# Moving a mixture-of-experts router from VectorE to GpSimd, and two batches' first statistics to the start

## The chip, the cores and the metric

One core of one Trainium2 chip runs the kernel. The metric is the device time of an execution in microseconds (us), as the median of several runs. The engines have the short names of the profile: PE is TensorE, DVE is VectorE, ACT is ScalarE, POOL is GpSimd, SP is SyncE, which only issues DMAs. Each has its own instruction queue, executed in order, and they are held together by semaphores.

## The reference

A transformer layer on x of 4 batches, 512 tokens, 128 channels:

```
x = x + attention(layernorm(x))       # 16 heads of 8, v = k, softmax over 512 keys
x = x + moe(layernorm(x))
# moe: gate = softmax(x @ w_gate.T) over 8 experts; the two best per token
# y_e = gelu(x @ W1[e] + b1[e]) @ W2[e] + b2[e]; out = sum of gate_e * y_e over the two
```

The reference evaluates every expert for every token. The kernel evaluates only the two chosen ones: it sorts the tokens into blocks of 128 that share an expert.

## The kernel before, in words

**Order.** Everything is written out by hand, one program per engine; `between` (L1041) says which small job of VectorE stands behind which maximum. Attention goes batch by batch (b = 0 to 3), each in 16 slots. In one slot TensorE computes four score tiles SM (128x512, L1206) for the row maxima, two pairs of score tiles ST for the exponentials (L1241), a transposition or other job in the bank MISC, and the value products AV (L1253). VectorE takes the four row maxima (L855) of the next heads; SM has two buffers, so the third score tile of a slot waits for the first's maximum. ScalarE takes the exponentials (L753). Between them stand the first normalization of a later batch, and the second normalization and the routing of the batch before.

**First normalization.** `first_stats` and `ln_aggregate` on VectorE (L809 to L817), a power on GpSimd (`inv_sqrt`, L455 and L456), the application on ScalarE (L635). Batch 0 has it at the very start; batch 1 in slot 0 of batch 0, batch 2 in slot 6 of batch 0, batch 3 in slot 6 of batch 1.

**Routing of batch b,** done in batch b+1 (for batch 3, in the first blocks of the expert stage):
- slot 8: the eight best logits and their indices (`top_values`, `top_experts`) on VectorE;
- slot 9: `name_top`, `choose` (L900 to L912): the indices as floats, and a 0/1 matrix `chosen`, from which TensorE ranks the tokens in slot 10 (L1334 to L1338);
- slots 11 and 12: `count_new`, `add_up`, `open_blocks`, `place_experts`, `place` (L924 to L968): how many blocks each expert gets, and each token's row `pos`;
- on GpSimd: `scatter_all` (L528), eight indirect DMAs by `pos`, and behind them the additions `add_out` (L462) of the running batch;
- behind batches 1 and 3: `compare_ends`, `name_blocks` (L973 to L983): the expert of each of 23 blocks. All but the indices was on VectorE.

**Expert stage.** 46 blocks v, 23 for batches 0 and 1 (f = 0) and 23 for batches 2 and 3. For block v TensorE multiplies up (L1307 to L1309), VectorE adds the bias (L1007), ScalarE applies gelu (L665), and two blocks later TensorE multiplies down (L1325). Four blocks are a group gq. When a group is done, ScalarE's `take_y` (L673) copies it from PSUM into one of three buffers ysb, and GpSimd's `send_results` (L538) scatters it by four indirect DMAs. `take_y` of group gq waits until group gq-3 has been sent, and it stands in ScalarE's queue between two gelus:

```
def take_y(gq):
    act.wait_ge(down_done, group_first(gq) + group_len(gq))
    if gq >= 3:
        act.wait_ge(y_sent[(gq - 3) // NQ][gq % 3], ring_sent(gq - 3))
```

GpSimd's own queue at the end is: `add_out(3, 3)`, `inv_sqrt(3, 1)`, `rest_x2(3)`, `scatter_all(3)`, then `send_results` for all twelve groups. SyncE loads the sorted rows of group 6 (the first of f = 1) when all scatters of batches 2 and 3 have landed (`load_slots`, L369).

**link.** On one engine, an operation that reads what the one ahead of it has written waits for it through a semaphore (`link`); two that don't depend on each other follow without one.

Of the kernel before, what the change touches and what calls it, by code (L numbers as in the profile page):

```python
# [7 lines left out]
ALU = mybir.AluOpType  # L8
# [7 lines left out]
P = 128  # L16
# [4 lines left out]
def preln_attention_moe(nc, x, wq, bq, wk, bk, w_gate, W1, b1, W2, b2, out):  # L21
# [23 lines left out]
    with ExitStack() as ctx:  # L45
# [38 lines left out]
        ve = sb("ve", [P, 2, T], F32)  # L84
        rstd = sb("rstd", [P, 2, T], F32)
        minus = sb("minus", [P, 2, T], F32)
        shift = sb("shift", [P, 2, T], F32)
# [30 lines left out]
        pickd = sb("pickd", [P, 2, T, E], F32)  # L118
        chosen = sb("chosen", [P, T, E], F16)
# [6 lines left out]
        pos_f = sb("pos_f", [P, 2, T], F32)  # L126
# [50 lines left out]
        s_grid = sem("s_grid")  # L177
# [35 lines left out]
        x2lo_done = sem("x2lo_done")  # L213
        chosen_done = sem("chosen_done")
# [28 lines left out]
        WARM = 9  # L243
        W_SLOTS = (0, 1, 2, 7, 8, 9, 12, 13)
# [88 lines left out]
        def _(sp):  # L333
# [5 lines left out]
            sp.dma_start(w1[:, :, :], W1.rearrange("e d h -> d e h")).then_inc(s_wf[0], 16)  # L339
            sp.dma_start(rows[0:E, :], w_gate).then_inc(s_rows, 16)  # L340
            sp.dma_start(rows[E:NROW, :], b1.rearrange("e (c h) -> (e c) h", h=P)).then_inc(s_rows, 16)
            for b in (1, 2):
                sp.dma_start(xt[:, b, :, :], x[b].rearrange("(t p) c -> p t c", p=P)).then_inc(x_in[b], 16)
            sp.dma_start(w2[:, :, :].rearrange("p e (c d) -> p e c d", c=HC),
# [94 lines left out]
        def _(pool):  # L439
# [7 lines left out]
            def inv_sqrt(b, ln):  # L447

                pool.wait_ge(ln_ve[ln], b + 1)
                if b == 0 and ln == 0:  # L450
                    pool.tensor_tensor(rstd[:, ln, :], ve[:, ln, :], neg_half[:, :], ALU.pow).then_inc(ln_rstd[ln], 1)
                    return
                if b >= 1:
                    pool.wait_ge(ln_done[ln], T * b)
                link(pool.tensor_tensor(rstd[:, ln, :], ve[:, ln, :], neg_half[:, :], ALU.pow))  # L455
                pool.tensor_tensor(shift[:, ln, :], minus[:, ln, :], rstd[:, ln, :], ALU.mult).then_inc(ln_rstd[ln], 1)  # L456
# [15 lines left out]
            pool.memset(kTm[:, 0, :, :, :], 0.0).then_inc(s_kTm, 1)  # L472
# [6 lines left out]
            pool.iota(blk_i[:, :, :], pattern=[[1, NB], [0, E]], base=0, channel_multiplier=0).then_inc(s_grid, 1)  # L479
# [12 lines left out]
            pool.memset(kTm[:, 1, :, :, :], 0.0).then_inc(s_kTm, 1)  # L492

            def lo_part(b, n):

                pool.wait_ge(aug_hi, 5 * b + 2 * n + 1)
                qb = q_aug[:, b % 2, :, :, :]
                dst, hi, c0 = [(k_aug[:, :, :, 16:24], k_aug[:, :, :, 0:8], C), (qb[:, :, :, 8:16], qb[:, :, :, 0:8], 0)][n]
# [944 lines left out]
```

## Time and profile before

| | |
|---|---|
| median of 3 runs | 385.55 us (384.42 to 386.39) |
| the profiled execution's own time | 384.67 us |
| its span, first to last instruction | 382.9 us |
| mean granted clock of PE | 0.949 of full speed |
| PE, DVE, ACT, POOL busy | 325.4, 260.8, 245.5, 138.8 us |
| start to 30 us | loads, batch 0's projections and first maxima |
| 30 to 273 us | attention, four batches |
| 273 to 362 us | the 46 expert blocks |
| 362 to 383 us | the last results sent, gathered and stored |

Every share of busy time is an average over these four stages, which have different limits, so each part of the change has to be read in the stage where it stands. Where a row shows idle time in brackets, that is the idle time of the engine just before the instruction, with the name of what ended it.

### The profile page before, as it was taken

The page shows a single profiled execution, that of the slowest core. Times are in us where ns is not written, and L with a number is a line of the kernel's source. Part 1 is how long each engine was busy: PE and PEld are TensorE (multiplying, and loading weights), DVE is VectorE, ACT ScalarE, POOL GpSimd, SP SyncE. Part 2 cuts the span into 40 slices and gives each one's busy share as a digit, 9 for nine tenths or more (in the row PEclk, how much of TensorE's full clock was granted, in tenths as well). Part 3 has the DMA queues.
Part 4 walks back from the last instruction along what each step waited for, and adds up shares of the span by engine and source line. Part 5 has one row for each costly group of instructions (what it writes and reads, how often), then busy time and mean ns, then how long its engine had stood idle before and what let it go on. Part 6 is the DMA issues. An engine that isn't in the chain of part 4 may idle for free.

```text
span 382.9 us, 7406 instructions
## 1 busy us (share of the span) xinstructions
PE 325.4 (85%) x2476; PEld 169.1 (44%) x2476; DVE 260.8 (68%) x665; ACT 245.5 (64%) x340; POOL 138.8 (36%) x154
## 2 busy tenths in 40 slices
PE   5777889799988989998898989999989999999800
PEld 2502323222322423342333322323579999999800
DVE  5496789577778789786689988785347644448204
ACT  1406868989859886657886566868857656555400
POOL 4993203212015105402200711103621777775550
PEclk9657999999999999999999999999999999999955
DMA  4989201100010100000110151000143778788114
GB/s 126 335 215 202 50 0 30 27 2 0 0 30 0 41 18 30 28 1 2 27 29 0 51 174 56 2 0 16 48 150 124 240 250 257 237 258 298 63 46 159
DMA packets 32839, 34.67 MB, mean 91 GB/s; under 512 B 3098, under 2 KB 23618, under 8 KB 32804
## 3 DMA queue, kind: packets, MB, share of 16 engines
q1 hardware_dynamic: 30308, 29.06, 26.1%
q0 software_dynamic: 2496, 5.15, 4.1%
q8 instruction: 21, 0.34, 0.4%
q14 instruction: 14, 0.11, 0.1%
HBM read 10.69 MB, written 9.25 MB: 52 GB/s over the span
## 4 chain that ended last, share of the span: by engine, by line
PE 54%; DVE 24%; ACT 9%; issue 6%; DMA 3%; POOL 1%; SPq 0%; POOLq 0%; DVEq 0%; ACTq 0%
DVE q_aug L855 14%; PE AV L1253 11%; PE ST L1325 10%; PE SM L1206 9%; PE ST L1241 7%; ACT probs L753 3%; PE ST L1307 3%; PE ST L1308 2%; PE ST L1309 2%; DVE q_aug L862 2%; DMA bqk<-L_attn_bk 2%; ACT xn L635 2%; ACT qT L641 2%; DVE stats L809 2%; PE MISC L1261 2%
## 5 line engine op out<-in xcount | busy, mean ns | idle before, releaser
L855 DVE TENSOR_REDUCE q_aug<-SM 128x1 f16<-128x512 f32 x240 | 153.5, 688 | 45.2 <-PE SM L1206 44.2
L753 ACT ACTIVATE probs<-ST 128x1024 f32<-128x1024 f32 x128 | 125.7, 1024 | 39.2 <-PE ST L1241 38.9
L1206 PE MATMUL SM<-kTm,qT 128*128 128x512 f16 x240 | 84.0, 388 | 14.9 <-DVE q_aug L855 9.7
L1241 PE MATMUL ST<-qT,kTm 128*128 128x512 f16 x256 | 76.2, 383 | 5.0 <-ACT qT L641 4.9
L1253 PE MATMUL AV<-probs,v_aug 128*32 128x512 f32 x512 | 68.2, 605 | 2.1 <-ACT avs L745 2.0
L1206 PEld LDWEIGHTS SM<-kTm,qT 128*128 128x128 f16 x240 | 19.8, 97 | 95.8 <-DVE q_aug L855 86.0
L528 POOL DMA_INDIRECT xs<-x2s,pos x32 | 31.5, 986 | 83.8 <-DVE pos L968 75.3
L1007 DVE TENSOR_TENSOR w<-ST,wblk 128x512 f32<-128x512 f32 x46 | 31.7, 691 | 37.5 <-PE ST L1309 34.9
L538 POOL DMA_INDIRECT yt<-w,dest x46 | 44.7, 972 | 20.1 <-issue 12.8
L665 ACT ACTIVATE w<-w 128x512 f32<-128x512 f32 x46 | 29.0, 630 | 35.0 <-DVE w L1007 32.2
L1325 PE MATMUL ST<-w 128*128 x368 | 50.9, 282 | 0.0
L1325 PEld LDWEIGHTS ST<-w 128*128 128x128 f32 x368 | 44.7, 192 | 0.1
L1241 PEld LDWEIGHTS ST<-qT,kTm 128*128 128x128 f16 x256 | 23.9, 98 | 33.0 <-issue 9.8
L1307 PE MATMUL ST<-xgT,wblk 128*128 128x128 f16 x184 | 33.2, 219 | 0.9 <-issue 0.5
L1309 PE MATMUL ST<-xgT,wblk 128*128 128x128 f16 x184 | 33.2, 219 | 0.0
L1308 PE MATMUL ST<-xgT,wblk 128*128 128x128 f16 x184 | 33.2, 219 | 0.0
L641 ACT ACTIVATE qT<-MISC 128x512 f16<-128x512 f16 x16 | 9.6, 598 | 23.2 <-PE MISC L1228 23.2
L462 POOL TENSOR_TENSOR x<-xt,att 128x128 f32<-128x128 f32 x16 | 7.0, 457 | 40.2 <-DVE att L876 40.1
L1017 DVE SCALAR_TENSOR_TENSOR x<-probs,wgt,x 128x128 f32<-128x128 f32 x32 | 9.0, 345 | 15.8 <-DMA probs<-yt 15.8
L1307 PEld LDWEIGHTS ST<-xgT,wblk 128*128 128x128 f16 x184 | 18.1, 98 | 2.8 <-issue 2.7
L1308 PEld LDWEIGHTS ST<-xgT,wblk 128*128 128x128 f16 x184 | 18.0, 98 | 0.4
L1309 PEld LDWEIGHTS ST<-xgT,wblk 128*128 128x128 f16 x184 | 18.0, 98 | 0.0
(166 smaller groups left out, 367.3 us busy)
## 6 DMA issues: line engine op xcount, KB each, us to landing
wblk<-wpk SPq DMA_DIRECT2D x46, 258.0 KB, 2.6
xg<-xs SPq DMA_DIRECT2D x10, 260.0 KB
xs<-xg SPq DMA_DIRECT2D x4, 520.0 KB, 9.2
w<-L_ffn_W SPq DMA_DIRECT2D x1, 2048.0 KB, 11.6
kTm<-kT SPq DMA_DIRECT2D x32, 64.0 KB, 2.0
probs<-yt SPq DMA_DIRECT2D x4, 512.0 KB, 4.8
xt<-L_attn_x SPq DMA_DIRECT2D x4, 256.0 KB, 6.4
out<-x SPq DMA_DIRECT2D x4, 256.0 KB
```

What stands on the lines that cost most here:

```text
L528: pool.indirect_dma_start(out=xs[b // 2], out_offset=bass.IndirectOffsetOnAxis(ap=pos[:, b, r, t:t + 1], axis=0), in_=x2s[:, t, :], in_off ...
L538: pool.indirect_dma_start(out=yt[f], out_offset=bass.IndirectOffsetOnAxis(ap=dest[:, f, 4 * q + j:4 * q + j + 1], axis=0), in_=ysb[:, gq % ...
L753: act.activation(probs[:, n % 4, :, :], ST[:, n % 2, :, :], ACT.Exp, scale=SCALE).then_inc(exp_done, 1)
L855: dve.tensor_reduce(q_aug[:, b % 2, m % 4, m // 4, 24:25], SM[m % 2][:, :], AX.X, ALU.max, negate=True).then_inc(sm_max, 1)
L1007: dve.tensor_tensor(hb[:, v % 2, :].rearrange("p (c n) -> p c n", c=HC), UP[v % 2].rearrange("p (c n) -> p c n", c=HC), wblk[:, v % RW, 2 ...
L1206: pe.matmul(SM[m % 2][:, :], qT0[:, b % 2, h // 4, P * (m % 4):P * (m % 4) + P], kTm[:, b % 2, h // 4, h % 4, :], start=True, stop=True).t ...
L1241: mm = pe.matmul(ST[:, n % 2, k % 2, :], kTm[:, b % 2, g, k, P * c:P * c + P], qT1[:, g % 2, :], start=True, stop=True)
L1253: last = pe.matmul(AV[32 * j:32 * j + 32, :], v_aug[:, b % 2, c, 4 * g + j, :], probs[:, (2 * u + j // 2) % 4, j % 2, :], start=(c == 0), ...
L1307: pe.matmul(col, wb[:, P * c:P * c + P], xgT[:, gq % 2, j, 0, :], start=True, stop=False)
L1308: pe.matmul(col, wb[:, P * c:P * c + P], xgT[:, gq % 2, j, 1, :], start=False, stop=False)
L1309: last = pe.matmul(col, wb[:, F + P * c:F + P * c + P], xgT[:, gq % 2, j, 0, :], start=False, stop=True)
L1325: last = pe.matmul(dst, hf[:, v % HR, P * c:P * c + P], w2[:, bass.ds(expert[v], 1), P * c:P * c + P].rearrange("p a n -> p (a n)"), start ...
```

## The change

- **Routing to GpSimd.** All that follows `top_experts` goes to GpSimd's queue as `route(b)`: `choose`, `count_new`, `open_blocks`, `place`, ahead of `scatter_all(b)`. `name_blocks(0)` comes behind the scatters of batch 1, `name_blocks(1)` ahead of the scatters of batch 3. The written-out operations differ: a comparison of two tensors becomes a subtraction and a comparison with zero, a reduction over 8 becomes three additions of halves, and the counts are kept in rows rather than blocks, which saves the multiplications by 128.
- **First statistics.** Batch 1's stand on VectorE between `first_xT` and the first bias, batch 2's between the two biases, with the aggregation behind the second. ve, rstd, minus and shift get a row per batch, since three batches' values now live at a time. Batch 3's stay in slot 6 of batch 1.
- **Small ones.** The memset of q_aug's second half and the copies of the constants go to GpSimd's start; the two memsets of kTm write 32-bit words, half as many; on SyncE the loads of batches 1 and 2 stand ahead of the first expert weights; from batch 2 on GpSimd clears one column of q_aug.

```diff
+            first_stats(1)
+            ln_aggregate(1, 0)
             dve.wait_ge(s_w, 64)
-            for n in range(2):
-                first_add_bias(n)
+            first_add_bias(0)
+            first_stats(2)
+            first_add_bias(1)
+            ln_aggregate(2, 0)
...
-                    if b == 0 and s == 0:
-                        first_stats(1)
-                        ln_aggregate(0)
-                    if b == 0 and s == 3:
-                        dve.memset(q_aug[:, 1, :, :, :].rearrange("p t h r -> p (t h r)").bitcast(U32), 0).then_inc(s_aug0, 1)
-                    if b == 0 and s == 7:
-                        read_grid()
...
-                if (s, k) == (9, 0):
-                    name_top(b - 1)
-                if (s, k) == (9, 2):
-                    choose(b - 1)
-                if (s, k) == (11, 0):
-                    count_new(b - 1)
-                if (s, k) == (11, 1):
-                    add_up()
-                if (s, k) == (11, 2):
-                    open_blocks(b - 1)
-                if (s, k) == (11, 3):
-                    place_experts(b - 1)
-                if (s, k) == (12, 1):
-                    place(b - 1)
...
+            def count_new(b):
+
+                pool.wait_ge(misc_free, misc_no["rk", b] + 1)
+                count = ranks[:, 64:64 + E]
+                if b % 2:
+                    link(pool.tensor_tensor(excess[:, :], count, room[:, :], ALU.subtract))
+                    count = excess[:, :]
+                link(pool.tensor_tensor(over[:, :, :], count.unsqueeze(2).broadcast_to([P, E, 4]), thr[:, :, :], ALU.subtract))
+                link(pool.tensor_scalar(over[:, :, :], over[:, :, :], 0.0, None, ALU.is_gt))
+                link(pool.tensor_tensor(over[:, :, 0:2], over[:, :, 0:2], over[:, :, 2:4], ALU.add))
+                link(pool.tensor_tensor(over[:, :, 2], over[:, :, 0], over[:, :, 1], ALU.add))
+                link(pool.tensor_scalar(nblk[:, 0, E:2 * E], over[:, :, 2], float(P), None, ALU.mult))
+                for k in range(3):
+                    link(pool.tensor_tensor(nblk[:, k + 1, E:2 * E], nblk[:, k, E:2 * E],
+                                            nblk[:, k, E - (1 << k):2 * E - (1 << k)], ALU.add))
...
+            def route(b):
+
+                choose(b)
+                count_new(b)
+                open_blocks(b)
+                place(b)
...
+                route(b - 1)
                 scatter_all(b - 1)
+                if b == 2:
+                    name_blocks(0)
                 for g in range(3):
                     add_out(b, g)
...
             rest_x2(3)
+            route(3)
+            name_blocks(1)
             scatter_all(3)
             for gq in range(NF * NQ):
                 send_results(gq)
```

Three places where the order of an engine changes:

VectorE at the start, from the copy of xT on (x is the loaded batch, SM the projections, ST the transposed queries). Before:

```order
L868 COPY xT<-SM 128x512
L828 TENSOR_TENSOR qkf<-SM,bqk 128x512 x2
L844 TENSOR_TENSOR k_aug<-qkf,k_aug 128x64x8
L844 TENSOR_TENSOR q_aug<-qkf,q_aug 128x64x8
L850 COPY qT<-ST 128x1024 x2
```

and with the change:

```order
L981 COPY xT<-SM 128x512
L921 BN_STATS stats<-xt 128x6 x4
L927 BN_AGGR mv<-stats 128x2 x4
L929 TENSOR_SCALAR minus<-mv 128x4
L930 TENSOR_SCALAR ve<-mv 128x4
L941 TENSOR_TENSOR qkf<-SM,bqk 128x512
L921 BN_STATS stats<-xt 128x6 x4
L941 TENSOR_TENSOR qkf<-SM,bqk 128x512
L927 BN_AGGR mv<-stats 128x2 x4
L929 TENSOR_SCALAR minus<-mv 128x4
L930 TENSOR_SCALAR ve<-mv 128x4
L957 TENSOR_TENSOR k_aug<-qkf,k_aug 128x64x8
```

Two batches' statistics and aggregations now stand around the two bias additions.

GpSimd in the expert stage, behind the second normalization of batch 3. Before:

```order
L455 TENSOR_TENSOR rstd<-ve,neg_half 128x4
L456 TENSOR_TENSOR shift<-minus,rstd 128x4
L518 TENSOR_TENSOR x2s<-xn,x2s 128x4x128
L528 DMA xs<-x2s,pos 2944x260 x8
L538 DMA yt<-w,dest 4992x128 x46
```

and with the change, where 28 more rows of the routing (from the cast of the indices to the cast that writes pos) stand ahead of these:

```order
L608 TENSOR_TENSOR upto<-blk,ends 128x23x8 x2
L611 TENSOR_SCALAR upto<-upto 128x368
L613 TENSOR_TENSOR upto<-upto 128x23x8
L614 TENSOR_TENSOR upto<-upto 128x23x4
L615 TENSOR_TENSOR upto<-upto 128x23x2
L616 TENSOR_TENSOR exp_s<-upto 128x23
L617 TENSOR_SCALAR exp_s<-exp_s 128x23
L618 TENSOR_TENSOR exp_s<-exp_s 128x23
L619 TENSOR_SCALAR exp_f<-exp_s 128x23
L620 CAST exp_i<-exp_f 128x23
L637 DMA xs<-x2s,pos 2944x260 x8
L647 DMA yt<-w,dest 4992x128 x46
```

The whole routing and the block names now stand ahead of the scatters (xs) and, with them, of the sends (yt).

VectorE in the expert stage, from the addition of a bias (w from ST) behind the indices of batch 3. Before:

```order
L1007 TENSOR_TENSOR w<-ST,wblk 128x512
L900 CAST topf<-topi 128x8
L916 TENSOR_SCALAR x2s<-dest 128x4
L917 COPY x2s<-topf 128x4
L906 TENSOR_TENSOR pickd<-iota,topf 128x32 x2
L909 TENSOR_TENSOR chosen<-pickd 128x32
L912 TENSOR_TENSOR lsh<-top 128x32
L1007 TENSOR_TENSOR w<-ST,wblk 128x512
L924 TENSOR_TENSOR excess<-ranks,room 128x8
```

and with the change:

```order
L1009 MAX_INDEX topi<-top,lgs 128x8 x4
L1036 TENSOR_TENSOR w<-ST,wblk 128x512 x2
L1019 TENSOR_TENSOR same<-xg,exp_f 128x4
L1020 TENSOR_TENSOR same<-xg,same 128x4
L1021 TENSOR_TENSOR dest<-same,spare 128x4
L1036 TENSOR_TENSOR w<-ST,wblk 128x512 x2
L1026 TENSOR_REDUCE gsum<-gexp 128x4
```

Between the bias additions only the row names of the sends and the gate weights are left.

## Rows read from the trace of the kernel before

**Rows 1.** The page, part 4: the chain that ended last, by engine.

```profile
PE 54%; DVE 24%; ACT 9%; issue 6%; DMA 3%; POOL 1%; SPq 0%; POOLq 0%; DVEq 0%; ACTq 0%
```

**Rows 2.** Stage table of the expert stage: us, then busy us (instructions) per engine, clock.

```profile
core 0: us, PE busy (x) PEld busy (x) DVE busy (x) ACT busy (x) POOL busy (x), PEclk, DMA share, GB/s
290.00:362.00 72.00, 71.68 (x909) 70.82 (x908) 39.82 (x112) 40.67 (x64) 46.01 (x48) 1.00 0.67 220
```

**Rows 3.** Waits of TensorE: us in total, times, longest.

```profile
PE SM L1206 <- DVE q_aug L855: 9.7, 18, 1.4
```

**Rows 4.** Timeline of VectorE (start, us, instruction, idle before), a plain slot of batch 3.

```profile
245.77 2.52 DVE L855 TENSOR_REDUCE q_aug<-SM 128x1 f16<-128x512 f32 x4 [0.62 <-PE SM L1206]
```

**Rows 5.** Timeline of VectorE, slots 0 and 3 of batch 0.

```profile
34.73 0.86 DVE L809 BATCH_NORM_STATS2 stats<-xt 128x6 f32<-128x128 f32 x4
...
49.27 0.91 DVE L1120 MEMSET q_aug<- 128x1024 uint32 x1 [0.16 <-issue]
```

**Rows 6.** Timeline of TensorE: the six waits for VectorE named in the text.

```profile
36.94 0.39 PE L1206 MATMUL SM<-kTm,qT 128*128 128x512 f16 x1 [1.19 <-DVE q_aug L855]
...
50.78 0.39 PE L1206 MATMUL SM<-kTm,qT 128*128 128x512 f16 x1 [0.75 <-DVE q_aug L855]
...
61.13 0.39 PE L1206 MATMUL SM<-kTm,qT 128*128 128x512 f16 x1 [0.33 <-DVE q_aug L855]
...
207.88 0.39 PE L1206 MATMUL SM<-kTm,qT 128*128 128x512 f16 x1 [0.64 <-DVE q_aug L855]
...
222.29 0.39 PE L1206 MATMUL SM<-kTm,qT 128*128 128x512 f16 x1 [1.14 <-DVE q_aug L855]
...
257.43 0.39 PE L1206 MATMUL SM<-kTm,qT 128*128 128x512 f16 x1 [0.27 <-DVE q_aug L855]
```

**Rows 7.** Timeline of VectorE at the start: two biases and the low part.

```profile
11.18 0.69 DVE L828 TENSOR_TENSOR qkf<-SM,bqk 128x512 f32<-128x512 f32 x1 [2.49 <-PE SM L1172]
12.81 0.69 DVE L828 TENSOR_TENSOR qkf<-SM,bqk 128x512 f32<-128x512 f32 x1 [0.94 <-PE SM L1172]
...
14.20 0.69 DVE L844 TENSOR_TENSOR k_aug<-qkf,k_aug 128x512 f16<-128x512 f32 x1 [0.69 <-ACT k_aug L601]
```

**Rows 8.** Timeline of GpSimd: linked selects, an addition, a linked pair, scatter, send.

```profile
20.82 0.72 POOL L488 TENSOR_SCALAR_AFFINE_SELECT two<-two 128x128 f16<-128x128 f16 x2
...
276.13 0.46 POOL L462 TENSOR_TENSOR x<-xt,att 128x128 f32<-128x128 f32 x1 [0.85 <-DVE att L876]
278.51 1.04 POOL L455 TENSOR_TENSOR rstd<-ve,neg_half 128x4 f32<-128x4 f32 x1 [1.93 <-DVE ve L817]
279.63 0.20 POOL L456 TENSOR_TENSOR shift<-minus,rstd 128x4 f32<-128x4 f32 x1
...
295.60 1.05 POOL L528 DMA_INDIRECT xs<-x2s,pos  x1 [11.32 <-DVE pos L968]
...
305.88 0.97 POOL L538 DMA_INDIRECT yt<-w,dest  x1 [0.30 <-issue]
```

**Rows 9.** Timeline of ScalarE: batch 3's ranks; take_y of group 3; gelu of block 19.

```profile
290.03 0.21 ACT L702 ACTIVATE ranks<-MISC 128x72 f32<-128x72 f32 x1
...
313.25 0.60 ACT L673 ACTIVATE w<-ST 128x512 f32<-128x512 f32 x1 [0.47 <-DMA yt<-w,dest]
313.82 0.63 ACT L665 ACTIVATE w<-w 128x512 f32<-128x512 f32 x1
```

**Rows 10.** Timeline of TensorE: down of block 19.

```profile
316.74 1.11 PE L1325 MATMUL ST<-w 128*128 x8
```

**Rows 11.** Stage table (columns as in rows 2): near the start, and the end.

```profile
32.00:34.00 2.00, 1.64 (x5) 0.20 (x2) 1.41 (x3) 1.74 (x3) 0.00 (x0) 0.66 1.25 204
...
362.00:364.00 2.00, 0.12 (x2) 0.00 (x0) 0.00 (x0) 0.49 (x1) 1.70 (x2) 1.00 0.10 33
364.00:366.00 2.00, 0.00 (x0) 0.00 (x0) 0.00 (x0) 0.00 (x0) 1.39 (x3) 0.61 0.18 61
```

**Rows 12.** Timeline of TensorE: the first matmuls behind the first eight maxima.

```profile
28.88 0.58 PE L1228 MATMUL MISC<-ident,q_aug 128*128 128x128 f16 x4 [1.48 <-DVE q_aug L862]
```

**Rows 13.** DMA issues, 5 to 8 us: KB each, us from issue to landing.

```profile
xt<-L_attn_x SPq DMA_DIRECT2D x2, 256.0 KB, 9.9
```

More of the change, by code:

```diff
@@ new lines, in place @@
+            def place(b):
+                for r in range(2):
+                    last = pool.tensor_tensor(pos_p[:, r, :, :], pickd[:, r, :, :], pos_e[:, :, :], ALU.mult)
+                link(last)
+                pp = pos_p[:, :, :, :].rearrange("p r t e -> p (r t) e")
+                link(pool.tensor_tensor(pp[:, :, 0:4], pp[:, :, 0:4], pp[:, :, 4:8], ALU.add))
+                link(pool.tensor_tensor(pp[:, :, 0:2], pp[:, :, 0:2], pp[:, :, 2:4], ALU.add))
+                link(pool.tensor_tensor(pp[:, :, 2], pp[:, :, 0], pp[:, :, 1], ALU.add))
+                pool.tensor_copy(pos[:, b, :, :].rearrange("p r t -> p (r t)"), pp[:, :, 2]).then_inc(pos_done, 1)
@@ new lines, in name_blocks @@
+            def name_blocks(f):
+                for h in range(2):
+                    last = pool.tensor_tensor(upto[:, :, h, :], blk[:, :, :],
+                                              ends[:, h, :].unsqueeze(1).broadcast_to([P, NB, E]), ALU.subtract)
+                link(last)
+                link(pool.tensor_scalar(upto[:, :, :, :], upto[:, :, :, :], 0.0, None, ALU.is_ge))
+                u = upto[:, :, 0, :]
+                link(pool.tensor_tensor(u, u, upto[:, :, 1, :], ALU.add))
+                link(pool.tensor_tensor(u[:, :, 0:4], u[:, :, 0:4], u[:, :, 4:8], ALU.add))
+                link(pool.tensor_tensor(u[:, :, 0:2], u[:, :, 0:2], u[:, :, 2:4], ALU.add))
+                link(pool.tensor_tensor(exp_s[:, 0, :], u[:, :, 0], u[:, :, 1], ALU.add))
+                link(pool.tensor_scalar(exp_s[:, 1, :], exp_s[:, 0, :], float(E), float(E), ALU.is_ge, ALU.mult))
+                link(pool.tensor_tensor(exp_s[:, 0, :], exp_s[:, 0, :], exp_s[:, 1, :], ALU.subtract))
+                link(pool.tensor_scalar(exp_f[:, f, :], exp_s[:, 0, :], float(E - 1), None, ALU.min))
+                pool.tensor_copy(exp_i[:, f, 0:NB], exp_f[:, f, :]).then_inc(ex_done, 1)
@@ L929, in add_up @@
-            def add_up():
-                for k in range(3):
-                    link(dve.tensor_tensor(nblk[:, k + 1, E:2 * E], nblk[:, k, E:2 * E],
-                                           nblk[:, k, E - (1 << k):2 * E - (1 << k)], ALU.add))
-            def open_blocks(b):
-                if b % 2:
-                    link(dve.tensor_scalar(ends[:, 1, :], nblk[:, 3, E:2 * E], ends[:, 0, E - 1:E], None, ALU.add))
-                else:
-                    link(dve.tensor_copy(ends[:, 0, :], nblk[:, 3, E:2 * E]))
-                link(dve.tensor_tensor(first[:, :], ends[:, b % 2, :], nblk[:, 0, E:2 * E], ALU.subtract))
@@ L962, in place @@
-            def place(b):
-                for r in range(2):
-                    last = dve.tensor_tensor(pos_p[:, r, :, :], pickd[:, r, :, :], pos_e[:, :, :], ALU.mult)
-                link(last)
-                link(dve.tensor_reduce(pos_f[:, :, :], pos_p[:, :, :, :], AX.X, ALU.add))
-                dve.tensor_copy(pos[:, b, :, :], pos_f[:, :, :]).then_inc(pos_done, 1)
-            def compare_ends():
-                for h in range(2):
-                    last = dve.tensor_tensor(upto[:, :, h, :], ends[:, h, :].unsqueeze(1).broadcast_to([P, NB, E]),
-                                             blk[:, :, :], ALU.is_le)
-                link(last)
```

185 lines of the change are left out of this document (83 added, 102 removed).

## The prediction

> **What bounds the kernel now.** I read the chain that ended last first, for the engines that can set the end. TensorE holds 54% of it, VectorE 24%, GpSimd 1% [rows 1]: work taken from VectorE may pay, and GpSimd looks as if it had room. The table by stage then shows that the expert stage, 290 to 362 us, is TensorE alone, busy 71.68 of 72.00 us [rows 2]. In it VectorE's work hides, and whatever stops TensorE costs in full. So a gain can come only from attention, 30 to 273 us. There the list of waits says how much TensorE ever waits for VectorE's row maxima: 9.7 us, 18 times [rows 3]. That caps the gain, though the change takes far more work than that off VectorE. The timeline shows why most of it is hidden: in a slot that gives VectorE only its four maxima it idles 0.62 us [rows 4], while TensorE turns to the value products, so some 0.6 us of extra work per slot is free.
>
> **The change, part by part.**
>
> *First statistics and the q_aug memset, batch 0.* The statistics of batch 1 stand ahead of a maximum [rows 5]; TensorE waits 1.19 us behind them [rows 6]. The memset of 0.91 us [rows 5] gives the wait of 0.75 us at 50.78, and batch 2's statistics the 0.33 us at 61.13 [rows 6]. Moved to the start, these go: 1.19 + 0.75 + 0.33 = 2.3 us. The six small instructions of read_grid at slot 7 stand where ScalarE is busy without a break with weights: nothing.
>
> *The same statistics in the first 15 us.* VectorE is idle 2.49 us before its first bias, 0.94 us before the second and 0.69 us before its low part [rows 7]. The three pieces put there take about 1.5 us (0.86 us for the statistics [rows 5], the aggregation beside it), 0.9 us and 0.6 us: they fit, if the inputs are there. Cost 0. The queue move that brings the inputs forward is the condition; it is a rival below. The memsets of kTm, now with half the elements, lie ahead of nothing that waits.
>
> *Routing of batches 0 to 2.* Three of the waits fall to it: 0.64 us at 207.88 (place_experts stands between two maxima), 1.14 us at 222.29 (name_blocks), 0.27 us at 257.43 (choose) [rows 6]. The slot after the second is shorter than a plain one, so I count 0.9 of it: 0.64 + 0.9 + 0.27 = 1.8 us. The rest of this routing was hidden and its going gives nothing. Gain of both parts: 4.1 us; at most 4.3, all six waits in full; at least 2.8, without the three under 0.7 us, where ScalarE or another wait may stand just behind.
>
> *What GpSimd pays for it.* No row shows these operations there, so I price them from the nearest. A pair that is linked by a semaphore starts 1.04 us + 0.08 us apart, and the second, 128x4, takes 0.20 us [rows 8]: a small linked operation costs 0.28 us. A 128x128 one takes 0.46 us [rows 8], so (0.46 - 0.20) / 124 = 2.1 ns an element: 0.34 us for 128x32, 0.66 us for 128x184, link included. From the ranks to pos, batch 3 has 11 linked operations of up to 16 elements and 9 of 32, two that aren't linked and a last cast: 11 x 0.28 + 9 x 0.34 + 0.6 = 6.7 us. Behind it, ahead of the scatter, stands name_blocks: two of 184 (0.57 + 0.66), one of 368 (1.0), 184 (0.66), 92 (0.46), 46 (0.37), four of 23 (1.3) and a cast (0.2): 5.2 us. The ranks are ready at 290.24 [rows 9]; pos then comes at 296.9, the block names at 302.2, the first scatter at about 302.3 instead of 295.60 [rows 8]. The delay of all that follows on GpSimd, D, is **6.7 us**.
>
> The Trainium skill (Perfetto Trace Analysis, GPSIMD Engine Instruction) says that a GpSimd instruction's span can't be relied on, and that one should time by start-to-start spacing. By spans alone the 29 links of 0.08 us vanish and D would be 4.4 us, which lies in the first rival below; the spacing in this trace shows the links, so I keep 6.7.
>
> *Who waits for it.* Behind the eight scatters GpSimd sends group 0's results, from 305.88 us [rows 8]. Its y buffer is one of three, and ScalarE's take_y of group 3 needs it back: in this trace it already waits 0.47 us for that send and starts at 313.25 [rows 9]. There is no slack there at all. ScalarE's queue is in order, so the gelu of block 19 stands behind: it ends at 314.45 [rows 9], and TensorE's down of block 19 starts at 316.74 [rows 10]. The slack of TensorE is 316.74 - 314.45 = 2.3 us, and its stall is D - 2.3 = **4.4 us**. Later groups add nothing: GpSimd sends one in four issues of 0.97 + 0.30 us [rows 8], 5.1 us a group, and TensorE needs 6.9 us for four blocks (72 us for some 42 of the 46 [rows 2]). The load of group 6 waits for the scatters too; with some 2 us for their landing and 3 for its own it is in by 318, before the down that stalls.
>
> *Clock.* TensorE's last matmul ends at 362.1; the granted clock is 1.00 in 362 to 364 and 0.61 in the next 2 us [rows 11], so it fell from 2.4 to 1.2 GHz at 364.4, with TensorE idle since 362.1. A stall of 4.4 us is such an idle stretch, in the middle of the stage. At the start the clock came back to 2.4 GHz between 32 and 34 us (mean 0.66, so at 33.4) [rows 11], TensorE having resumed at 28.88 [rows 12]: half speed for 4.5 us, and that loses 2.2 us. Between 0 and 2.2 I take 1.1, since nothing in the rows is a stall of just this kind.
>
> *Batch 2's routing,* by the same prices, ends some 1.2 us later than on VectorE; the additions behind its scatters had 0.85 us to spare [rows 8]. Little is left for the second normalization of batch 3 to wait: 0.2 us.
>
> **Sum:** -4.1 + 4.4 + 1.1 + 0.2 = +1.6 us. The profiled execution took 384.67 us, so 386.3; it lies 0.9 us below the median of the runs, 385.55, and against the median this is **387.1 us**.
>
> **Rivals.**
>
> *GpSimd is cheap.* If a small linked operation costs 0.20 us, link included, the same count gives D = 4.3: a stall of 2.0 us and no fall of the clock, -4.1 + 2.0 + 0.2 = -1.9. If the elements cost nothing besides, D is 1.4 and lies under the slack of 2.3: no stall, -3.9. Between them -2.9, 382.7 us. For it: the second of the pair has a span of 0.20 us only. Against: the 0.08 us behind the first. It decides below D = 6, where the stall equals the gain.
>
> *GpSimd is dear.* Two linked selects of 0.29 us take 0.72 us from the first's start to the second's end [rows 8]: 0.43 apart. At 0.15 us more a link (0.43 for 0.28) pos comes at 299.9, the names at 306.5, D = 11, the stall 8.7, and the clock costs 2.2: -4.1 + 8.7 + 2.2 + 0.2 = +7.0, 392.6 us. This is the slower side, and the place is the same take_y. For it: many of the operations have broadcast or strided operands, which no row shows. The Trainium skill (GPSIMD Engine Reference, Performance versus the Vector engine) gives 1.96 times VectorE's time for a long add; the nearest rows here, 0.20 us for 128x4, show no such ratio at this size, and by it D would be near 9.
>
> *Inputs late at the start.* The loads of batches 1 and 2 landed 9.9 us after their issue, behind the first expert weights [rows 13]. Now they stand ahead of these, but still behind the two bias broadcasts in the same queue. If batch 1's comes 1.3 us after VectorE could use it, the first bias waits, in front of everything: +1.3, 388.4 us.
>
> *The gain isn't there.* Where VectorE's waits go, ScalarE or TensorE's own order may be as late: half of the 4.1 is lost and the stall stays, +3.7, 389.2 us.
>
> **How the numbers follow.** 0.5%, 1.9 us, is about what a measurement of this kernel can tell from no change. Chances: the forecast 0.42, cheap 0.25, dear 0.18, late inputs 0.08, no gain 0.07. The forecast with D between 5 and 8 spans -1 to +4, so of its 0.42 I give 0.02 to faster, 0.23 to the same, 0.17 to slower. Of cheap, 0.17 is faster; dear is slower but for 0.01; late inputs halve; of no gain 0.06 is slower. Faster 0.19, same 0.37, slower 0.44. The range is 382 to 392: below lies the cheaper half of the cheap one, above the dearer half of the dear one, about 1 in 10 each.
>
> **What would show it.** Right: TensorE's six waits [rows 6] are gone; attention ends some 4 us sooner; name_blocks on GpSimd takes about 5 us and the first scatter starts about 12 us after batch 3's ranks instead of 5.4; ScalarE waits some 7 us for group 0's send ahead of group 3's take_y, and TensorE has one stall of 4 us near block 19, with a lower clock after it. Wrong: no such stall, or names in under 3 us (cheap); VectorE waiting for an input load before the first bias; an attention stage that isn't shorter.

## The result, and the profile after

The changed kernel takes 390.88 us (median of 4 runs, 389.13 to 391.25) against 385.35 us for the kernel before in the same comparison (384.42 to 386.39): 1.0142 times, with an interval of 1.0109 to 1.0175. **It is slower by 1.4%.** In a second comparison (e5 below) it was 389.90 against 386.84 us: 1.0088 (1.0032 to 1.0143). I forecast 387.1 us. The profiled execution has a span of 389.2 us, 6.3 us more than that of before.

The chain that ended last, by engine, after (page, part 4):

```profile
PE 48%; DVE 18%; issue 11%; ACT 10%; POOL 8%; DMA 4%; SPq 1%; POOLq 1%; DVEq 0%; ACTq 0%
```

GpSimd stood in this chain with 1% [rows 1]; now it has 8%. VectorE has lost a quarter of its share. Work has moved from an engine that was waited for now and then to one that is now waited for once, but long. The list of TensorE's waits, after, says where (us in total, times, longest):

```profile
PE SM L1191 <- DVE q_aug L968: 4.6, 8, 1.4
PE SM L1166 <- DVE k_aug L957: 2.9, 1, 2.9
PE ST L1310 <- ACT w L777: 2.8, 1, 2.8
...
PE MISC L1254 <- DMA xg<-xs: 1.7, 1, 1.7
PE MISC L1262 <- ACT xn L747: 1.6, 1, 1.6
...
PE MISC L1319 <- POOL chosen L553: 0.5, 1, 0.5
```

The first line answers to [rows 3]: the waits for VectorE's maxima fell from 9.7 us to 4.6, and the six of [rows 6] are gone. The wait of 2.8 us for ScalarE's w (the gelu) and that of 1.7 us for gathered rows are new. The wait of 1.6 us for xn, batch 3's second normalization, was 1.0 us before. GpSimd's timeline, after, from batch 3's ranks to the first send:

```profile
290.30 0.21 POOL L563 TENSOR_TENSOR excess<-ranks,room 128x8 f32<-128x8 f32 x1 [1.05 <-ACT ranks L814]
...
296.94 0.20 POOL L603 CAST pos<-pos_p 128x8 uint32<-128x8 f32 x1
297.10 1.11 POOL L608 TENSOR_TENSOR upto<-blk,ends 128x184 f32<-128x184 f32 x2
298.30 1.13 POOL L611 TENSOR_SCALAR upto<-upto 128x368 f32<-128x368 f32 x1
...
302.38 0.20 POOL L620 CAST exp_i<-exp_f 128x23 int32<-128x23 f32 x1
303.19 1.16 POOL L637 DMA_INDIRECT xs<-x2s,pos  x1 [0.60 <-issue]
...
313.61 0.97 POOL L647 DMA_INDIRECT yt<-w,dest  x1 [0.30 <-issue]
```

Positions take 6.8 us from the ranks, names 5.5 us more (302.58 - 297.10). The first scatter starts 13.2 us after ScalarE's copy of the ranks (290.01), where before it was 5.6 [rows 8, 9]: D = 7.6 us. The first send comes at 313.61 instead of 305.88. ScalarE's timeline, after, at take_y of group 3:

```profile
312.04 0.63 ACT L777 ACTIVATE w<-w 128x512 f32<-128x512 f32 x1 [0.68 <-DVE w L1036]
320.21 0.60 ACT L785 ACTIVATE w<-ST 128x512 f32<-128x512 f32 x1 [7.54 <-DMA yt<-w,dest]
320.71 1.14 ACT L777 ACTIVATE w<-w 128x512 f32<-128x512 f32 x2
```

The wait of 0.47 us [rows 9] has become 7.54. The gelus of two blocks stand behind it in one row (x2), and TensorE's timeline, after, shows who waits for the first of them:

```profile
318.03 0.61 PE L1254 MATMUL MISC<-ident,xg 128*128 128x128 f16 x8 [1.74 <-DMA xg<-xs]
...
321.47 2.07 PE L1310 MATMUL ST<-w 128*128 x8 [2.77 <-ACT w L777]
```

The down of block 19 starts 4.73 us later than in [rows 10]. It takes 2.07 us instead of 1.11: the clock has fallen, as the stage table of after shows in its clock column:

```profile
310.00:320.00 10.00, 6.96 (x90) 6.59 (x88) 2.53 (x7) 1.96 (x3) 7.56 (x9) 1.00 0.50 161
320.00:330.00 10.00, 8.53 (x88) 8.44 (x89) 3.17 (x7) 5.93 (x10) 7.79 (x8) 0.83 0.63 203
...
72.00:74.00 2.00, 2.00 (x12) 0.51 (x5) 0.82 (x2) 2.00 (x4) 0.12 (x1) 0.56 0.00 0
...
128.00:130.00 2.00, 2.00 (x11) 0.70 (x8) 0.63 (x2) 0.60 (x1) 0.00 (x0) 0.50 0.00 0
```

That was to be expected for 320 to 330 us, but not for the two last rows: in attention, too, TensorE ran at 1.2 GHz instead of 2.4 twice for a few us, which the first profile of before does not have. Just before them stand these two waits of TensorE, after:

```profile
71.42 1.18 PE L1238 MATMUL AV<-probs,v_aug 128*32 128x512 f32 x8 [2.04 <-ACT avs L857]
...
124.85 0.39 PE L1191 MATMUL SM<-kTm,qT 128*128 128x512 f16 x1 [1.37 <-DVE q_aug L968]
```

Finally the start. VectorE's timeline, after, at the rows that answer to [rows 7]:

```profile
10.32 0.88 DVE L921 BATCH_NORM_STATS2 stats<-xt 128x6 f32<-128x128 f32 x4 [1.65 <-DMA xt<-L_attn_x]
...
11.79 0.68 DVE L941 TENSOR_TENSOR qkf<-SM,bqk 128x512 f32<-128x512 f32 x1
...
14.68 0.69 DVE L957 TENSOR_TENSOR k_aug<-qkf,k_aug 128x512 f16<-128x512 f32 x1
```

The input of batch 1 did come late, at 10.32, and the first bias waited behind its statistics: 11.79 instead of 11.18. That is the third rival of the prediction, with 0.6 us. By the first copy of qT the delay has grown to 1.72 us. In between stand TensorE's sixteen transposes of k, 1.87 us instead of 1.05, and a wait of 1.89 us instead of 1.48 [rows 12] behind the eight first maxima.

**Where the time went.** To follow a loss through the program I compare the starts of the same ScalarE instructions in two profiles: the first copy of qT, the copies of avs (one per four slots of attention) and of gathered rows (one per group of blocks). The table gives each as it stands against the first profile of before, in us; "+" is later (the first copy of qT starts at 31.22 in after, at 29.50 in before: +1.72). All profiles of the experiments below are in it.

| kernel | qT 1 | avs 2 | avs 6 | avs 10 | avs 16 | rows 6 | rows 12 |
|---|---|---|---|---|---|---|---|
| before, start in us | 29.50 | 71.61 | 133.23 | 194.34 | 273.97 | 310.68 | 352.35 |
| after | +1.72 | -0.82 | +1.62 | +1.41 | -0.57 | -0.11 | +6.37 |
| after, again (e5) | -0.36 | -2.76 | -2.73 | -2.94 | -4.92 | -4.50 | +1.80 |
| e1 batch 3 on VectorE | -0.84 | -3.21 | -3.17 | -3.38 | -5.34 | -4.68 | -4.67 |
| e2 only names on VectorE | +1.12 | -1.42 | -0.10 | -0.30 | -2.25 | -1.14 | +0.51 |
| e3 four y buffers | +0.22 | -2.55 | -1.29 | -1.49 | -3.44 | -2.12 | +1.26 |
| e4 statistics late | +0.87 | -1.78 | +0.60 | +0.40 | -1.55 | -1.14 | +5.20 |
| e6 e1, two waits less | +1.24 | -2.50 | -3.20 | -3.40 | -5.37 | -3.46 | -3.45 |
| e7 e1, statistics in gaps | +0.78 | -1.76 | -0.45 | -0.65 | -2.61 | -1.15 | -1.15 |
| e8 e1 with both | +0.48 | -3.08 | -3.78 | -3.98 | -5.95 | -5.59 | -5.58 |
| e10 the same again | +0.47 | -3.25 | -3.96 | -4.17 | -6.13 | -4.66 | -4.35 |
| before, again (e9) | +0.09 | +0.29 | +1.47 | +1.48 | +1.47 | +1.63 | +1.66 |
| e11 before, two waits less | +0.11 | -0.88 | -1.58 | -1.59 | -1.60 | -0.58 | -0.57 |

Read "after" from left to right. It starts 1.72 us late, gains 2.54 by the second avs, loses 2.44 in the two half-speed stretches, gains 1.98 from the tenth to the sixteenth avs, loses 0.46 between the sixteenth avs and the sixth copy of rows, where TensorE waits for batch 3's second normalization, and loses 6.48 from the sixth to the last copy of rows. The gains are the two that the prediction named; the last loss is the stall.

### The profile page after: what moved, and what is told of

Same layout as the page of the kernel before. It is cut to its first block, busy times and chain, and to the rows that moved or that the text cites. A ratio compares the mean times of both kernels' runs of the same rounds, so it can differ in the third digit from the quotient of the medians.

```text
span 389.2 us, 7433 instructions
## 1 busy us (share of the span) xinstructions
PE 330.3 (85%) x2476; PEld 172.7 (44%) x2476; DVE 244.4 (63%) x554; ACT 245.0 (63%) x340; POOL 171.8 (44%) x305
## 4 chain that ended last, share of the span: by engine, by line
PE 48%; DVE 18%; issue 11%; ACT 10%; POOL 8%; DMA 4%; SPq 1%; POOLq 1%; DVEq 0%; ACTq 0%
PE AV L1238 11%; PE SM L1191 10%; DVE q_aug L968 10%; PE ST L1226 7%; PE ST L1310 7%; ACT probs L865 3%; DVE q_aug L975 2%; POOL xs L637 2%; ACT xn L747 2%; ACT qT L753 2%; PE ST L1292 2%; PE ST L1294 2%; POOL yt L647 2%; DMA xt<-L_attn_x 2%; PE ST L1293 2%
## 5 line engine op out<-in xcount | busy, mean ns | idle before, releaser
L1226 PE MATMUL ST<-qT,kTm 128*128 128x512 f16 x256 | 77.4, 388 | 5.0 <-ACT qT L753 4.9
L1238 PE MATMUL AV<-probs,v_aug 128*32 128x512 f32 x512 | 69.0, 611 | 2.5 <-ACT avs L857 2.3
L1310 PE MATMUL ST<-w 128*128 x368 | 51.9, 285 | 2.8 <-ACT w L777 2.8
L1310 PEld LDWEIGHTS ST<-w 128*128 128x128 f32 x368 | 45.6, 195 | 3.0 <-issue 2.9
L1292 PE MATMUL ST<-xgT,wblk 128*128 128x128 f16 x184 | 33.7, 221 | 0.7 <-issue 0.5
L1294 PE MATMUL ST<-xgT,wblk 128*128 128x128 f16 x184 | 33.7, 221 | 0.0
L1293 PE MATMUL ST<-xgT,wblk 128*128 128x128 f16 x184 | 33.7, 221 | 0.0
L521 POOL TENSOR_TENSOR wpk<-w,wpk 128x512 f16<-128x512 f32 x8 | 9.3, 1161 | 29.7 <-ACT wpk L821 29.7
L1292 PEld LDWEIGHTS ST<-xgT,wblk 128*128 128x128 f16 x184 | 18.3, 99 | 2.4 <-issue 2.3
L1293 PEld LDWEIGHTS ST<-xgT,wblk 128*128 128x128 f16 x184 | 18.2, 99 | 0.5
```

Of the source, the lines that this page charges most:

```text
L1226: mm = pe.matmul(ST[:, n % 2, k % 2, :], kTm[:, b % 2, g, k, P * c:P * c + P], qT1[:, g % 2, :], start=True, stop=True)
L1238: last = pe.matmul(AV[32 * j:32 * j + 32, :], v_aug[:, b % 2, c, 4 * g + j, :], probs[:, (2 * u + j // 2) % 4, j % 2, :], start=(c == 0), ...
L1292: pe.matmul(col, wb[:, P * c:P * c + P], xgT[:, gq % 2, j, 0, :], start=True, stop=False)
L1293: pe.matmul(col, wb[:, P * c:P * c + P], xgT[:, gq % 2, j, 1, :], start=False, stop=False)
L1294: last = pe.matmul(col, wb[:, F + P * c:F + P * c + P], xgT[:, gq % 2, j, 0, :], start=False, stop=True)
L1310: last = pe.matmul(dst, hf[:, v % HR, P * c:P * c + P], w2[:, bass.ds(expert[v], 1), P * c:P * c + P].rearrange("p a n -> p (a n)"), start ...
```

## Experiments

My theory after this reading: the whole loss from 310 us on is GpSimd's queue, which reaches TensorE through the y buffers; the rivals put the loss ahead of the experts, or on the gather.

**e1: batch 3's routing and the second half's names back on VectorE.** All else as changed.

```
-            route(3)
-            name_blocks(1)
             scatter_all(3)
...
+                    if i == 5:
+                        choose(b)
+                    if i == 6:
+                        count_new(b)
+                    if i == 7:
+                        open_blocks()
+                        place(b)
+                    if i == 8:
+                        compare_ends()
                         gate_weights(b)
+                    if i == 9:
+                        name_blocks(1)
```

> The changed kernel, with the whole routing of batch 3 (from the top-two indices to the positions) and the naming of the second half's blocks back on VectorE, as before the change; batches 0 to 2 stay on GpSimd. Theory A (the delay D = 7.6 us of GpSimd's queue reaches TensorE through the y buffers): the first scatter of batch 3 comes about 5.5 us after the ranks, the send of group 0 near 306, ScalarE's wait ahead of take_y of group 3 falls from 7.54 to under 1 us, TensorE's 4.5 us of waits near block 19 and the half-speed stretch behind it go, together 6.4 us: 384.5 us. Rival B (the loss lies ahead of the expert stage: 1.7 us at the start and about 3 us of half-speed clock in attention, and the stall only takes the place of another wait): under 2 us better, 389 to 391.

Measured: 381.44 us (380.16 to 383.23), 0.9889 of before (0.9819 to 0.9959). ScalarE's take_y of group 3:

```profile
308.65 0.60 ACT L784 ACTIVATE w<-ST 128x512 f32<-128x512 f32 x1 [0.55 <-DMA yt<-w,dest]
```

The wait is 0.55 us again, and the scatter stands 5.57 us behind the ranks (285.22, 290.79). From the sixth to the last copy of rows nothing is lost (-4.68, -4.67). Rival B is out. But the median, 3 us below theory A's 384.5, fell by 9.4 us, 3 more than the 6.5 us that the trace of after gives to the stall.

**e2: only the names on VectorE.** `name_blocks(1)` leaves GpSimd; VectorE does it in step 12, behind a wait for the positions.

```
             route(3)
-            name_blocks(1)
             scatter_all(3)
...
+                    if i == 12:
+                        dve.wait_ge(pos_done, B)
+                        compare_ends()
+                        name_blocks(1)
```

> The changed kernel, with only the naming of the second half's blocks on VectorE, in step 12 of the expert stage; the routing of batch 3 stays on GpSimd. This takes 5.4 us of the 7.6 off the path to the sends, so D is 2.2. Theory A (TensorE has a slack of 2.3 us ahead of the down of block 19, what exceeds it is lost): no stall or under 0.3 us, 384.5 to 385, the same as with the whole routing on VectorE. Rival C (no slack: every microsecond of D is lost): 2.2 us more than with the whole routing on VectorE, about 386.7.

Measured: 383.99 us (380.28 to 385.45), 0.9941 (0.9904 to 0.9979). The first scatter stood 7.9 us behind the ranks, D = 2.3 as meant. ScalarE's timeline:

```profile
315.78 0.60 ACT L784 ACTIVATE w<-ST 128x512 f32<-128x512 f32 x1 [4.13 <-DMA yt<-w,dest]
```

and TensorE's:

```profile
317.03 1.15 PE L1328 MATMUL ST<-w 128*128 x8 [1.26 <-ACT w L776]
```

TensorE lost 1.65 us between the sixth and the last copy of rows. In its own frame (1.14 us ahead of before at the sixth copy of rows) take_y came 3.7 us late, not 2.3. Some 0.5 us of this is that the ranks were only 0.6 us ahead of before. Another 0.7 is that take_y stood 4.2 us behind the start of group 0's last issue, against 3.5 in before and 2.8 in after. 3.7 less the slack of 2.3 is 1.4, near the wait of 1.26. So the slack is there and the landing of a send varies by 1.4 us. By the medians (2.5 us above e1) rival C would do as well; they cannot decide between the two.

**e3: a fourth y buffer.** GpSimd is as late as in after.

```
+    RY = 4
...
+            return ysb[:, r, :, :] if r < 3 else qk_flat[:, 0:F].rearrange("p (j c) -> p j c", c=C)
...
-                if gq >= 3:
-                    act.wait_ge(y_sent[(gq - 3) // NQ][gq % 3], ring_sent(gq - 3))
+                if gq >= RY:
+                    act.wait_ge(y_sent[(gq - RY) // NQ][gq % RY], ring_sent(gq - RY))
```

> The changed kernel with a fourth y buffer (in the room of q and k, which is done with by then), nothing else: GpSimd is as late as before, but take_y of group 3 need not wait for group 0's send. Theory A (the y buffers carry the delay): ScalarE's wait of 7.54 us goes; what is left is TensorE's wait for the gathered rows, 1.7 us, and perhaps a lower clock behind it: 386 to 388 us. Rival D (the gather behind the late scatters, TensorE's wait of 1.74 us for xg, is what costs, and the y wait only lies beside it): TensorE still loses over 4 us there, 390 to 391.

Measured: 387.98 us (385.72 to 391.2), 1.0075 (1.0033 to 1.0116). ScalarE's wait is gone, but TensorE's list of waits now has:

```profile
PE MISC L1261 <- DMA xg<-xs: 3.5, 3, 1.4
```

It is at the upper edge of what theory A allows. The buffers carry part of the loss: 2 to 3 us of the median came back. The scatters' delay has a second way to TensorE, the gather of the second half's groups, which in after lay hidden beside the first. Of the 6.5 us lost in after between the sixth and last copy of rows, 3.4 are still lost here (-2.12 to +1.26). Rival D names that way rightly, but not its size. The cure is not a buffer: GpSimd must not be late.

**e4: first statistics behind the low parts.** Nothing ahead of the biases; the inverse roots behind v_aug's memset.

```
-            first_stats(1)
-            ln_aggregate(1, 0)
             dve.wait_ge(s_w, 64)
-            first_add_bias(0)
-            first_stats(2)
-            first_add_bias(1)
-            ln_aggregate(2, 0)
+            for n in range(2):
+                first_add_bias(n)
             for n in range(2):
                 first_lo_part(n)
+            first_stats(1)
+            ln_aggregate(1, 0)
+            first_stats(2)
+            ln_aggregate(2, 0)
```

> The changed kernel with the first statistics of batches 1 and 2 behind VectorE's low parts instead of ahead of and between the first biases (and GpSimd's inverse roots for them behind the memset of v_aug). Theory E (the statistics at the start, with their late input, delay everything by what TensorE shows: the first score matmuls behind the first maxima at 30.60 instead of 28.88): those start near 29.0 to 29.4 and the time falls by 1.2 to 1.7, to about 389.4. Rival F (ScalarE's weights in batch 0, or batch 3's second normalization ahead of the experts, are as late anyway): TensorE starts as early, but under 0.5 us is left at the end, 390.5 to 391.

Measured: 389.41 us (387.77 to 393.21), 1.0111 (1.0075 to 1.0148); the interval overlaps that of after, so the time decides nothing. TensorE's timeline in e4:

```profile
18.85 1.86 PE L1206 MATMUL ST<-kT,qT 32*128 32x512 f16 x4 [0.74 <-DVE qT L963]
...
29.74 0.59 PE L1213 MATMUL MISC<-ident,q_aug 128*128 128x128 f16 x4 [1.49 <-DVE q_aug L975]
```

The last row comes at 29.74, not at 29.0 to 29.4. The statistics only moved their delay to the copies of qT (0.74 us).

**e5: the changed kernel again.** By now four kernels with the same code up to the experts had reached the sixteenth avs 0.6 to 5.3 us ahead of before.

> The changed kernel as it is, once more, to tell what belongs to it and what to one execution of it. Four kernels with the same code up to the expert stage reached the end of attention 0.6, 5.3, 2.3 and 3.4 us ahead of the profiled execution of the kernel before, and where they part TensorE runs at half speed for a stretch. Theory G (these half-speed stretches fall by chance, in any execution): the start, the copy of avs near 70 us and the down of block 1 differ again from the first profile, the median stays 390 to 391, and the expert stage loses again 6 to 7 us against the kernel before. Rival H (they belong to the code): the same three stretches (1.7 us at the start, 1.3 us near 72, 1.2 us near 126) again.

Measured: 389.90 us (387.14 to 391.37), 1.0088. Theory G holds, with the median just under its 390: no half-speed stretch near 72 or 126 us this time (-2.76, -2.73, -2.94 in the table), the same stall again. TensorE's timeline:

```profile
313.37 0.61 PE L1254 MATMUL MISC<-ident,xg 128*128 128x128 f16 x8 [1.47 <-DMA xg<-xs]
...
316.77 1.77 PE L1310 MATMUL ST<-w 128*128 x8 [2.74 <-ACT w L777]
```

From the sixth to the last copy of rows it lost 6.30 us (first profile: 6.48). The stall belongs to the code; the stretches in attention and most of the late start belong to one execution.

**e6, e7, e8: a better kernel on the base of e1.** e6 takes the two waits of attention away. One expert's split of weights moves on ScalarE, and batch 3's first statistics move on VectorE:

```
-        W_SLOTS = (0, 1, 2, 7, 8, 9, 12, 13)
+        W_SLOTS = (0, 1, 2, 7, 9, 11, 12, 13)
...
-                if b == 1 and (s, k) == (6, 0):
+                if b == 1 and (s, k) == (7, 0):
                     first_stats(3)
-                if b == 1 and (s, k) == (6, 2):
+                if b == 1 and (s, k) == (7, 2):
                     ln_aggregate(3, 0)
```

> The kernel with batch 3's routing on VectorE (381.4 us), and two waits of TensorE in attention taken away: the split of one expert's weights moves from slot 8 to slot 11 (the copy of avs came 2.04 us late behind it), and the first statistics of batch 3 move from slot 6 to slot 7 of batch 1 (their small operation took 1.2 us beside a GpSimd subtraction on one partition, and TensorE waited 1.37 us). Theory I (TensorE is the bound there and a half-speed stretch starts with such waits): waits of at most 0.8 and 0.3 us, no half-speed stretch near 72 or 126, 378.5 to 379.5. Rival J (ScalarE has a backlog there and is as late one slot on): the wait at the copy of avs only moves, 380.3 to 381.4.

e7 puts the first statistics into VectorE's gaps at the start, and, as in e4, GpSimd's inverse roots for them behind the memset of v_aug (not shown):

```
             first_add_bias(0)
+            first_stats(1)
             first_add_bias(1)
+            ln_aggregate(1, 0)
             for n in range(2):
                 first_lo_part(n)
+            first_stats(2)
             for n in range(2):
                 first_qT(n)
+            ln_aggregate(2, 0)
```

> The kernel with batch 3's routing on VectorE, and the first statistics of batches 1 and 2 in VectorE's gaps at the start: batch 1's between the two biases, its aggregation behind the second, batch 2's behind the low parts, its aggregation behind the two copies of qT. Theory E (they delayed the first bias by up to 1.0 us, behind a late input or behind GpSimd's memset): the low part of k follows the first projection by 5.0 us as in the kernel before, the time falls by 0.5 to 1.0 to about 380.7. Rival F (what comes before the first score matmuls is given back at ScalarE's weights in batch 0): no difference that shows, 381.4.

e8 has both.

> All three: batch 3's routing on VectorE, the two waits of attention taken away, the first statistics in VectorE's gaps at the start. If each is worth what its theory says and they add up: 378 us; if the rivals hold, 381 us.

Measured against 386.84 us of before: e6 381.32 (0.9872, 0.9831 to 0.9913), e7 382.62 (0.9908, 0.9865 to 0.9951), e8 379.23 (377.97 to 380.89; 0.9822, 0.9775 to 0.987). In e6 both waits went about as theory I had it (0.86 us and none), and avs 2 to 6 gained where others lost. But its profile shows a late start and a half-speed stretch at the experts' beginning (-5.37 to -3.46), and its median is rival J's, about e1's 381.44. e7 shows no gain, and its median lies above both forecasts: the low part of k follows the first projection by 5.25 us in it, by 5.24 in e2, which has the statistics ahead. e8 lies between the two sums of its forecast. **e8 beats both kernels.** TensorE's wait at the copy of avs in it:

```profile
69.17 1.06 PE L1309 MATMUL AV<-probs,v_aug 128*32 128x512 f32 x8 [0.86 <-ACT avs L856]
```

**e9: the kernel before, again.**

> The kernel before as it is, for a second profile of it: its first shows no half-speed stretch in attention, and the wait at the copy of avs near 70 us is 1.67 us there, against 2.04 us in the seven profiles of changed kernels that have it, of which five have a half-speed stretch right behind it. Theory K (the kernel before has such stretches too, by chance): one somewhere between 60 and 130 us, or a start that differs by 1 us or more. Rival L (the shorter wait keeps the clock up): none, and the marks of attention within 0.3 us of the first profile's but for the start.

Measured: one execution, 386.99 us. Theory K holds. TensorE's timeline behind the wait at 124.71:

```profile
126.47 1.73 PE L1253 MATMUL AV<-probs,v_aug 128*32 128x512 f32 x8
```

1.73 us for eight, 1.06 at full speed; avs 6 is 1.2 us later than avs 2 against the first profile. The kernel before has such stretches too; its first profile just held none.

**e10: e8 again. e11: the kernel before with e6's two edits alone.**

> The kernel with batch 3's routing on VectorE, the two waits of attention taken away and the first statistics in VectorE's gaps, once more. Its waits near 70 and 122 us were 0.86 us and none, with no half-speed stretch in either of two profiles. Theory I (such a stretch needs one of the longer waits): again none between 40 and 270 us, 378 to 381. Rival: a stretch there as in the others, and a median above 381.

> The kernel before with only those two waits of attention taken away (one split of weights from slot 8 to 11, batch 3's first statistics from slot 6 to 7), nothing of the change. Theory M (the change less batch 3 is worth its 4 us, and these two edits are worth 1.5 to 2 by themselves): 383.5 to 384.5, 4 to 5 us above the kernel with all. Rival N (most of the gain of the kernel with all comes from these two edits): 381 or less.

Measured against 386.96 us of before: e10 379.85 (379.65 to 381.39; 0.98, 0.9747 to 0.9852), e11 383.78 (381.23 to 384.76; 0.9881, 0.9817 to 0.9945). e10 has one half-speed stretch after 270 us, at the experts' beginning, and none between 40 and 270. e11 lies in theory M's range, though the two edits alone are worth 3.2 us instead of 1.5 to 2, and the kernel with all stands 3.9 us below e11, just under the 4 to 5. That is what the change, less batch 3 and with its statistics in VectorE's gaps, is worth; e1 against before, with the statistics ahead of the biases and without the two edits, gave nearly the same, 3.95 us. With four runs each, both are sure to 2 or 3 us only.

## Why the prediction was right, and where its sizes were off

**Right: the gain.** First statistics and memset: 2.3 us forecast, 2.54, 2.40 and 2.37 us measured between the first copy of qT and the second avs in after, e5 and e1. Routing of batches 0 to 2: 1.8 forecast, 1.98, 1.98 and 1.96 between the tenth and sixteenth avs, and another 0.2 between the sixth and tenth. Together that is 4.5 to 4.7 us, a little over the 4.3 that I had called the most: four waits for the maxima of 0.2 to 0.3 us, which I hadn't counted, went too. The rival that the gain isn't there falls.

**Right: the place of the loss.** take_y of group 3, the gelu of block 19 behind it, one stall at its down, a lower clock after. The price of a small linked operation was near: 6.8 us for the positions (6.7 forecast), 5.5 for the names (5.2). With the 0.6 us ahead of the first scatter, which I had as 0.1, D is 7.6 us instead of 6.7. Both GpSimd rivals fall: D is neither 4.3 or less nor 11, and the D near 9 that stands beside the second without a working isn't met either.

**Too small: the stall and its clock.** Forecast 4.4 + 1.1. Measured 4.84 (from -0.11 to +4.73) and 1.64 us of clock, 6.5 together; 6.3 in e5. The term was mis-sized by 1 us, about half of it D and half clock. With the D of 7.6 my formula would give 5.3; the send of group 0 landed 0.7 us sooner behind its last issue than before. The clock's price fell between my bounds, 0 and 2.2 us, but the upper one came of a misreading. I counted half speed at the start from 28.88 us on; the page of before, in slices of 9.6 us, shows it before that (third digit, 19 to 29 us):

```profile
PEclk9657999999999999999999999999999999999955
```

That the price fell between the bounds is in part luck.

"The load of group 6 is in by 318, before the down that stalls" was right as far as it went: the transposes waited until 318.03. But I took that for the end of the matter; e3 shows that the gather alone would have cost 3.4 us.

**Too small: batch 3's beginning.** 0.2 forecast, 0.46 in after, 0.42 in e5. The way was the one forecast: batch 2's first scatter starts at 264.94 us instead of 264.00, while the sixteenth avs is 0.57 us earlier, so 1.5 us later against it (1.2 forecast); behind the scatters stand the additions that the second normalization of batch 3 needs. TensorE's wait for its xn is 1.53 to 1.61 us in all ten profiles with the change, e1 among them, and 1.02 in the three without it. Before:

```profile
PE MISC L1277 <- ACT xn L635: 1.0, 1, 1.0
```

The wait of 0.48 us for chosen adds little: before, a wait of 0.30 us for a copy of rows stood in its place.

**Wrong: "cost 0" at the start.** The rival of late inputs has its mechanism in the first profile, 0.6 us at the first bias. In e1, e2, e3 and e5 the statistics of batch 1 started at 8.4 to 9.0 us; there the small operations behind the statistics ran beside GpSimd's memset and were late for that reason (below); I had the memsets as lying ahead of nothing that waits. In all six profiles with the statistics ahead of the biases TensorE's wait behind the last of the eight maxima is 1.89 us, in before, e4 and e7 to e11 it is 1.48 or 1.49: 0.4 us, for a cause that I did not find (in after VectorE stands idle for 0.31 us ahead of its last maximum, and the profile names no engine for it).

**Missing from the sum: the clock in attention.** I took the profile of before as the kernel's time, with TensorE at full speed from 33 us on. It was an execution without a half-speed stretch in attention; e9 has one, worth 1.2 us. The first profile of after has two, worth 2.4, and e5 none. These stretches explain why the spans differ by 6.3 us where the sum of the code's own terms, with the measured sizes, is about 0.4 to 1 (start) - 4.6 + 0.5 + 6.4, some 3 us. The two comparisons of medians gave 5.5 and 3.1 us. The median of e1, 9.4 us below after, is also more than what its edit takes away in the traces, the 6.5 us of the stall; the rest of the 11 us between the two profiles lies ahead of the experts, in code that both share. Whether the stretches are more frequent in after than in before, or 4 runs are too few, stays open: no profile shows the other executions.

So the sign came out as the likeliest of the three classes and the time lies in the range, above the forecast: 1 us by the stall, about 1 by the start and batch 3's beginning, and the rest, as far as the profiles tell, by a clock that one profile could not show.

## What to carry to other kernels

Moving work to an idle engine costs what stands behind it in that engine's queue: follow the queue to the next thing another engine needs back (here a buffer returned by a send), and leave on the faster engine the one part that lies on that path. Here three batches of routing were well placed on GpSimd and the fourth was not; the same change without batch 3, and with two waits of attention removed, is 2% faster than before instead of 1% slower, and of these 7 us some 3 come from the two waits, which the kernel before could have been rid of as well (e11). And a single profile is one execution: take a second one of the kernel before, before a sum of a few us is built on it.

## What the runs showed of the hardware

**Half speed after short waits.** In the nine profiles that have both waits near 70 (1.66 to 2.04 us) and 124 us (1.35 to 1.37 us), six have a stretch at 1.2 GHz right behind one or both, worth 1.2 to 1.3 us each; the same code with the same waits has them in one execution and not in another (after and e5). Of the four profiles with these waits cut to 0.86 us or less, none has one there. That the waits bring the stretches on is not shown: none in four could still be chance, and the two waits of TensorE of 0.95 us near 110 and 174 us, which all thirteen profiles have, are followed by none, that for xn near 280 us (1.02 to 1.61 us) by one in five of thirteen.

**A small VectorE operation locked out by GpSimd.** The wait near 124 us has this cause, in after. VectorE's row, and GpSimd's:

```profile
122.93 1.21 DVE L929 TENSOR_SCALAR minus<-mv 128x4 f32<-128x4 f32 x1
```

```profile
121.98 2.12 POOL L528 TENSOR_TENSOR b2p<-wblk 1x1024 f16<-1x1024 f32 x1 [0.17 <-POOL x2s L534]
```

The VectorE operation, 0.17 us elsewhere, ends at 124.14, with GpSimd's (124.10); a maximum on VectorE that ran beside the same GpSimd instruction, at 121.32, was not held up. One slot later (e8) it took 0.17. In e1 the same operation took 1.25 us at 9.69, until GpSimd's memset of kTm ended at 10.92. The Trainium skill (SBUF — State Buffer, Who interferes with whom) has the rule: VectorE and GpSimd share a port pair, an instruction of the kind of `tensor_scalar` may need it, and who comes second waits for the whole instruction. The trace agrees with its 1.21 and 1.25 us. A wait of this kind looks in the list like VectorE being slow.

**The clock column can miss a slow stretch.** For 30 to 40 us the stage table of after gives 1.00, while the same score matmul takes 0.63 us at 30.98 and 0.39 us at 35.41 on TensorE's timeline:

```profile
30.98 0.63 PE L1191 MATMUL SM<-kTm,qT 128*128 128x512 f16 x1
...
35.41 0.39 PE L1191 MATMUL SM<-kTm,qT 128*128 128x512 f16 x1 [0.47 <-DVE q_aug L968]
```

The column's mean for the whole execution of after, 0.966, lies above the 0.949 of before, though after has the more half-speed stretches. Durations of equal instructions tell the clock better than the column.
